# A new order for the stage in front of a selective scan: one product for rank, B and C, bias as a row, z in gaps

## The edit

One product of u with W_xproj, turned so that tokens lie on the partitions (144 columns: C, rank, B), replaces three; VectorE copies B out of it, C and rank go to CL, and TensorE transposes them into CLT. A row of ones under the rank rows in CLT, and b_dt as a row under W_dt, bring the bias into the product dt. Tap 0 of the convolution is an activation of ScalarE from the copied tile. Max(x, 0) lands in delta, the polynomial in one tile q, and VectorE subtracts it; GpSimd only forms delta times u. xnT has a tile for each batch; the z products and their gates stand between other jobs in the orders of TensorE and ScalarE. The rates take two ops. The two DRAM tensors of diagonals become one: the second batch's diagonals are written over the first's, in the second quarter of the scan instead of the first, and one clearing of 8 MB goes. The lines that go are, but for the list of jobs, those shown above.

```diff
-    JOBS = of("xi", 0) + of("z", 0) + of("xi", 1) + [("low", 0, 0), ("B", 0, 0), ("dt", 0, 0), ("C", 0, 0), ("dt", 0, 1), ("dt", 0, 2), ("low", 1, 0)]
-    JOBS += [("dt", 0, 3), ("dt", 1, 0), ("C", 1, 0), ("dt", 1, 1), ("B", 1, 0)] + of("dt", 1)[2:] + of("z", 1)
+    XI0, XI1, Z0, Z1, DT0, DT1 = of("xi", 0), of("xi", 1), of("z", 0), of("z", 1), of("dt", 0), of("dt", 1)
+    X0, X1 = ([("x", b, j) for j in range(2)] for b in range(NB))
+    C0, C1 = ([("c", b, 0)] for b in range(NB))
+    U = [("du", i, 0) for i in range(NB * MB)]
+    ORDER = [("xT", 0, 0)] + XI0[0:3] + [("xT", 1, 0)] + XI0[3:4] + XI1[0:3] + X0 + XI1[3:4] + C0 + Z0[0:1]
+    ORDER += DT0[0:1] + X1[0:1] + DT0[1:2] + X1[1:2] + DT0[2:4] + U[0:1] + Z0[1:2] + C1 + U[1:2] + DT1[0:3] + U[2:3]
+    ORDER += Z0[2:3] + DT1[3:4] + U[3:4] + Z0[3:4] + Z1[0:1] + U[4:5] + Z1[1:3] + U[5:6] + Z1[3:4] + U[6:8]
+    JOBS = [job for job in ORDER if job[0] in ("xi", "z", "x", "dt")]
...
+        e_ = [sb(f"e{i}", [P, L]) for i in range(N_E)]
...
+        square, q = [xi[:, k, 0:L] for k in range(SQ)], xi[:, SQ, 0:L]
...
+            sp.dma_start(w_dt[NS:ONES, :], io["L0_attn_W_dt"]).then_inc(ld_w2, 16)
+            sp.dma_start(w_dt[ONES:ONES + 1, :], io["L0_attn_b_dt"].unsqueeze(0)).then_inc(ld_w2, 16)
...
+                if kind == "x":
+                    for c in range(N_CH):
+                        t0 = (m * N_CH + c) * P
+                        at = c // 2 * HALF + c % 2 * XW
                         for k in range(MB):
...
+                            last = nc.tensor.matmul(o[:, at:at + XW], u[:, b, k, t0:t0 + P], w_x[:, k, :], start=(k == 0), stop=(k == MB - 1))
                     return last
                 for half in range(2):
                     cols = slice(half * HALF, (half + 1) * HALF)
                     if kind in ("xi", "z"):
                         j = m + (MB if kind == "z" else 0)
                         for k in range(KD):
...
+                            last = nc.tensor.matmul(o[:, cols], w_in[:, k, j * P:(j + 1) * P], xnT[b][:, k, cols], start=(k == 0), stop=(k == KD - 1))
                     else:
...
+                        last = nc.tensor.matmul(o[:, cols], w_dt[NS:ONES + 1, m * P:(m + 1) * P], CLT[b][NS:ONES + 1, cols], start=True, stop=True)
                 return last
...
+            def copy_xi(b, m):
+                i = b * MB + m
+                full(act, ("xi", b, m))
+                if b:
+                    act.wait_ge(conv_step, (m + 1) * (TAPS - 1))
+                nc.scalar.activation(xi[:, m, HALO:HALO + L], slot(("xi", b, m))[:], ACT.Copy).then_inc(mm_act, 1)
+                emptied(act, ("xi", b, m))
+                nc.scalar.activation(u[:, b, m, :], xi[:, m, 0:L], ACT.Identity, scale=cw[:, m, 0:1], bias=cb[:, m:m + 1]).then_inc(tap0_done, 1)
...
+            def copy_CLT(b):
+                for half in range(2):
+                    act.wait_ge(CLT_full, b * 2 + half + 1)
+                    nc.scalar.activation(CLT[b][0:NS + R, half * HALF:(half + 1) * HALF], tp[half][0:NS + R].rearrange("p n c -> p (n c)"), ACT.Copy).then_inc(CLT_copied, 1)
+            def absolute(i):
+                b, m = BLOCKS[i]
+                full(act, ("dt", b, m))
+                nc.scalar.activation(delta[:, b, m, :], slot(("dt", b, m))[:], ACT.Relu)
+                reach(act, log_step, (i - N_E) * LOGS + 1)
+                reach(act, sq_done, (i - N_E + 1) * SQ)
+                nc.scalar.activation(e_[i % N_E][:], slot(("dt", b, m))[:], ACT.Abs).then_inc(abs_done, 1)
...
+            for m in range(2):
+                copy_xi(0, m)
             copy_x(1)
...
+            copy_xi(0, 2)
+            clear()
+            convolved(0, 0)
+            copy_xi(0, 3)
+            copy_xi(1, 0)
+            for m in range(1, MB):
+                convolved(0, m)
+            copy_xi(1, 1)
+            copy_xi(1, 2)
+            convolved(1, 0)
+            convolved(1, 1)
+            copy_xi(1, 3)
+            copy_CLT(0)
+            convolved(1, 2)
+            gate(0, 0)
+            convolved(1, 3)
+            absolute(0)
+            exponential(0)
             act.wait_ge(ld_w2, 16 * N_W2)
             nc.scalar.activation(alog[:], alog[:], ACT.Exp).then_inc(rates_exp, 1)
...
+            squares(0)
+            absolute(1)
+            exponential(1)
+            squares(1)
+            absolute(2)
+            exponential(2)
+            absolute(3)
+            exponential(3)
+            squares(2)
+            copy_CLT(1)
+            squares(3)
+            absolute(4)
+            gate(0, 1)
+            exponential(4)
+            squares(4)
+            absolute(5)
+            absolute(6)
+            exponential(5)
+            squares(5)
+            exponential(6)
+            gate(0, 2)
+            squares(6)
+            absolute(7)
+            gate(0, 3)
+            gate(1, 0)
+            exponential(7)
+            squares(7)
+            for m in range(1, MB):
+                gate(1, m)
...
+            def take_x(b, j):
+                job = ("x", b, j)
+                full(dve, job)
+                reach(dve, CLT_full, 2 * b)
+                src = slot(job)[:].rearrange("p (k n) -> p k n", k=2)[:, :, 0:2 * XW].rearrange("p k (c n) -> p k c n", c=2)
+                cs = slice(j * N_CH, (j + 1) * N_CH)
                 for s in range(QD):
...
+                    to = mem["B"][:, cs, (b * QD + s) * NS:(b * QD + s + 1) * NS]
+                    nc.vector.tensor_copy(to.rearrange("p (k c) n -> p k c n", c=2), src[:, :, :, NS + R:XW])
+                nc.vector.tensor_copy(CL[:, cs, :].rearrange("p (k c) n -> p k c n", c=2), src[:, :, :, 0:NS + R]).then_inc(CL_copied, 1)
+            def softplus(i):
                 b, m = BLOCKS[i]
...
                 dve.wait_ge(e_done, i + 1)
...
+                reach(dve, delta_done, i)
+                nc.vector.scalar_tensor_tensor(out=q, in0=e_[i % N_E][:], scalar=LOG1P_ROOT, in1=e_[i % N_E][:], op0=ALU.subtract, op1=ALU.mult).then_inc(log_step, 1)
                 for k, (_, height) in enumerate(LOG1P_QUADS):
                     dve.wait_ge(sq_done, i * SQ + k + 1)
                     dve.wait_ge(log_step, i * LOGS + k + 1)
...
+                    nc.vector.scalar_tensor_tensor(out=q, in0=square[k], scalar=LOG1P_SCALE ** 2 * height, in1=q, op0=ALU.add, op1=ALU.mult).then_inc(log_step, 1)
+                dve.wait_ge(log_step, (i + 1) * LOGS)
+                nc.vector.tensor_tensor(delta[:, b, m, :], delta[:, b, m, :], q, ALU.subtract).then_inc(delta_done, 1)
...
+            def negate_rates():
+                dve.wait_ge(rates_exp, 1)
+                for b in range(NB):
+                    to = mem["rates"][:, :, b * QD * NS:(b + 1) * QD * NS].rearrange("p k (h n) -> p h k n", h=QD)
+                    last = nc.vector.tensor_scalar(to, alog[:].rearrange("p (h k) n -> p h k n", h=QD), -1.0, None, ALU.mult)
+                last.then_inc(rates_done, 1)
+            dve.wait_ge(ld_v, 16)
+            for m in range(MB):
+                convolve(0, m)
+            for m in range(MB - 1):
+                convolve(1, m)
+            take_x(0, 0)
+            take_x(0, 1)
+            convolve(1, 3)
+            take_x(1, 0)
+            softplus(0)
+            take_x(1, 1)
+            softplus(1)
+            copy_du(0)
+            softplus(2)
+            copy_du(1)
+            softplus(3)
+            negate_rates()
+            softplus(4)
+            copy_du(2)
+            copy_du(3, (0,))
+            softplus(5)
+            copy_du(3, (1,))
+            softplus(6)
+            copy_du(4)
+            softplus(7)
+            for i in range(5, NB * MB):
                 copy_du(i)
+        @block.gpsimd
+        def _(pool):
+            pool.wait_ge(xT_full, NB * TA)
+            for i, (b, m) in enumerate(BLOCKS):
+                pool.wait_ge(delta_done, i + 1)
+                reach(pool, duT_full, 2 * (i - 1))
+                nc.gpsimd.tensor_tensor(du[i % 2], delta[:, b, m, :], u[:, b, m, :], ALU.mult).then_inc(du_done, 1)
...
+            def next_diagonal(n):
+                sp.dma_start(diagonal(mem["diag_dram"][bass.ds(n, 1), :]), mem["B"][:, BB - DIAG:BB, bass.ds(QD * NS + n, 1)],
+                             allow_slow_non_contiguous=True).then_inc(mem["diag_out"], 16)
+            def loads(at, opening=False, last=False):
                 quarter, b, turn = at.quarter, at.b, at.turn
                 for n in range(BODY):
...
                     else:
                         sp.wait_ge(in_full, at.tiles + QM * (n - N_C) + QM + IN_FREE)
                     state_n = bass.ds(turn * BODY + n, 1)
...
+                    block_rows = mem["diag_dram"][state_n, 0:P * DIAG * P].rearrange("a (p c t) -> p (a c) t", p=P, c=DIAG)
                     sp.dma_start(B_diag[n % N_C][:], block_rows).then_inc(row_in[n % N_C], 16)
...
+                    if quarter == 1 and not (opening and n < N_C):
```

(148 more changed lines are left out.)

137 lines of the change are left out of this document (32 added, 105 removed).

## The program it belongs to

```python
xz = xn @ W_in                                # xn: normalised x;  W_in 256 x 1024
xi, z = jnp.split(xz, 2, axis=-1)             # 512 + 512
u = jax.nn.silu(causal_conv4(xi) + conv_b)    # 4 taps, each channel by itself
x_dbl = u @ W_xproj                           # 512 x 144: rank 16, B 64, C 64
dt_r, Bm, Cm = x_dbl[..., :16], x_dbl[..., 16:80], x_dbl[..., 80:]
delta = jax.nn.softplus(dt_r @ W_dt + b_dt)
A = -jnp.exp(A_log)
# scan over t, for 512 channels x 64 states:
h = h * jnp.exp(delta[:, :, None] * A) + (delta * u)[:, :, None] * B_t[:, None, :]
y = jnp.einsum('bdn,bn->bd', h, C_t)
# then (y + u * D) * silu(z) @ W_out, residual, the other parts
```

## Where the time went without the edit

| | |
|---|---|
| median of 3 runs | 1765.57 us (1765.24 to 1771.44) |
| the profiled execution, its span | 1760.26 us, 1758.5 us |
| end of the stage in front of the scan (last copy into duT starts at 172.24 us; first instruction of the scan stage) | 173.8 us |
| first softplus op on VectorE, L562 | 82.1 us |
| VectorE: tap 0 (L528); softplus's first op alone (L562); three steps alone (L566) | 0.81; 1.21 to 1.23; 3.88 us |
| VectorE: eight ops for the rates (L573); two copies into duT (L554) | 5.22; 1.28 us |
| one table load of ScalarE | 1.28 us |
| busy in the whole span: TensorE, VectorE, ScalarE, GpSimd | 92%, 85%, 78%, 75% |

### Profiler output for the unedited kernel

How to read it: one execution, slowest core, us unless ns; L and a number is a source line. 1 busy time by engine, 2 the same in 40 slices (tenths; PEclk the granted TensorE clock), 3 DMA queues, 4 the chain that set the end, 5 groups by cost and what they waited for, 6 DMA issues and landing times. The chain is left out here.

```text
span 1758.5 us, 34311 instructions
## 1 busy us (share of the span) xinstructions
PE 1622.3 (92%) x11556; PEld 1379.9 (78%) x11556; DVE 1495.5 (85%) x1234; ACT 1362.8 (78%) x2382; POOL 1313.4 (75%) x601
## 2 busy tenths in 40 slices
PE   7968999999999999999999998999999989998995
PEld 3424898888899888889888888988888857776683
DVE  7586899999999999999999999999999455554366
ACT  3556999999989999999999999999999043332242
POOL 0053899999989999999999999999999112221533
PEclk9968899999999999999999999999999999998998
DMA  9741555454644444454444445444444464000564
GB/s 301 214 7 55 165 142 150 139 147 143 184 134 141 150 141 145 148 163 136 149 139 146 144 146 162 144 142 147 140 149 142 144 198 148 0 1 16 170 205 126
DMA packets 204331, 244.51 MB, mean 139 GB/s; under 512 B 80211, under 2 KB 166447, under 8 KB 203967
## 3 DMA queue, kind: packets, MB, share of 16 engines
q1 hardware_dynamic: 184735, 217.86, 41.6%
q10 hardware_dynamic: 16416, 16.78, 2.9%
q0 software_dynamic: 3072, 8.39, 1.5%
HBM read 199.46 MB, written 42.50 MB: 138 GB/s over the span
## 5 line engine op out<-in xcount | busy, mean ns | idle before, releaser
L940 POOL TENSOR_TENSOR prod<-x,C_all 128x1024 f32<-128x1024 f32 x496 | 1173.9, 2416 | 28.2 <-DVE x L861 26.8
L861 DVE TENSOR_TENSOR_SCAN x<-decay,inp 128x1024 f32<-128x1024 f32 x512 | 1140.7, 2272 | 17.7 <-PE inp L775 8.3
L744 ACT ACTIVATE inT<-duT,B_now 128x256 f32<-128x256 f32 x1536 | 640.1, 496 | 21.3 <-PE inp L775 13.5
L784 PE MATMUL yT<-ident,prod 128*128 128x128 f32 x4096 | 549.3, 277 | 47.3 <-DVE duT L876 6.9
L750 ACT ACTIVATE decay<-delta,rates_now 128x1024 f32<-128x1024 f32 x512 | 557.6, 1137 | 2.6 <-DVE x L861 2.6
L784 PEld LDWEIGHTS yT<-ident,prod 128*128 128x128 f32 x4096 | 448.6, 141 | 105.6 <-POOL prod L940 95.7
L770 PE MATMUL inp<-ident,inT 128*128 128x128 f32 x3072 | 428.7, 276 | 18.5 <-ACT inT L744 10.1
L770 PEld LDWEIGHTS inp<-ident,inT 128*128 128x128 f32 x3072 | 346.8, 142 | 45.4 <-DVE x L861 23.7
L775 PE MATMUL inp<-B_diag,duT 128*128 128x128 f32 x2048 | 314.4, 276 | 0.9 <-DMA C_all<-C_dram 0.9
L775 PEld LDWEIGHTS inp<-B_diag,duT 128*128 128x128 f32 x2048 | 270.7, 193 | 1.3 <-DMA C_all<-C_dram 1.3
L1121 POOL TENSOR_TENSOR p<-p,den 128x1232 f32<-128x1232 f32 x16 | 36.0, 2249 | 117.2 <-DVE den L1085 117.2
(11 more groups left out here) (183 smaller groups left out, 1166.4 us busy)
## 6 DMA issues: line engine op xcount, KB each, us to landing
C_all<-C_dram SPq DMA_DIRECT2D x256, 512.0 KB, 3.9
B_diag<-diag_dram SPq DMA_DIRECT2D x256, 128.0 KB, 3.6
diag_dram<-duT ACTq DMA_DIRECT2D x2, 8192.0 KB, 26.3
xs_dram<-zero SPq DMA_DIRECT2D x2, 2944.0 KB, 17.4
eo_dram<-eo SPq DMA_DIRECT2D x46, 128.0 KB, 2.2
xs<-xs_dram SPq DMA_DIRECT2D x22, 256.0 KB, 3.4
sz_dram<-sz SPq DMA_DIRECT2D x8, 512.0 KB, 2.6
sz_q<-sz_dram SPq DMA_DIRECT2D x4, 1024.0 KB, 6.9
```

What stands on the lines that cost most here:

```text
L744: last = nc.scalar.activation(inT[n % N_T][:, c, :], chunks(quarter)[:, c, :], ACT.Identity, scale=B_now[s][:, c, col:col + 1])
L784: last = nc.tensor.matmul(yT[:, c, k * P:(k + 1) * P], prod[i % N_PROD][:, c * P:(c + 1) * P], mem["ident"][:], start=start and c % 2 == 0 ...
L861: nc.vector.tensor_tensor_scan(state[i % N_STATE][:], decay[i % N_DECAY][:], bank(at, i)[:], 0.0, ALU.mult, ALU.add).then_inc(scan_done, 1)
L940: nc.gpsimd.tensor_tensor(prod[i % N_PROD][:], state[i % N_STATE][:], C_all[n % N_C][:], ALU.mult).then_inc(prod_done, 1)
```

## Timing with the edit

Run time went down by 1.7%.

The changed kernel took 1735.20 us (median of 4 runs, 1732.93 to 1738.13) against 1765.51 us before (1765.24 to 1771.44): 30.3 us less, ratio 0.9826 with a 95% interval of 0.9809 to 0.9842. The profiled execution took 1738.13 us, its span is 1736.3 us.

The account below looks back on a forecast made before the run. The stage before the scan, filled by no engine, delays everything later. Fill to 68 us, blocks about 61, copies and rates 4, GpSimd slowing, end about 5: stage end 145 instead of 174, so 1737 us, range 1723 to 1750.

Parts of the forecast that it names:

- No engine fills it, each waits in turn: First 174 us: work passes from TensorE through ScalarE, VectorE and GpSimd and back; GpSimd's subtraction waits 126.5 us for VectorE.
- TensorE sheds 30 us: Stage before the scan: the fused product, estimated at 16 us, replaces 47 us of products with u and for B.
- First softplus at 68 us instead of 82: Stage before the scan: the fill reaches the first softplus at about 68 us instead of 82.
- z in gaps leaves less for the end: Stage before the scan: z in gaps leaves less for its end, for more ScalarE table loads of 1.28 us each.
- A block of 7.6 us plus up to 2 for GpSimd: Each of VectorE's eight blocks: polynomial 5.1, subtraction 1.2, copies 1.3 us, plus up to 2 us of slowing by GpSimd.
- The rates in about 1 us: VectorE in the stage before the scan: the rates shrink from 5.22 to about 1 us.
- The end in about 5 us: End of the stage before the scan: the last delta times u, transposes and copies add about 5 us.
- The sum: Fill, eight blocks, other copies and rates, GpSimd slowing and end: stage ends at 138 to 152 us, taken as 145.
- The scan keeps its pace: Scan: moving the second diagonals' writes to the next quarter costs nothing; VectorE is busy 275.67 and 275.51 of 280 us.
- The feared stall of the third quarter: Scan, part of the strongest opposing case: second-quarter diagonal writes stall the third's first loads, eating the gain, ending at 1772 us.
- ScalarE and VectorE lock together: Part of the same opposing case: new fixed orders (three squares, one q) lock both engines, eating the gain, ending at 1772 us.

## Review

### Why the prediction was right

The forecast was 1737 us (1723 to 1750) and the time 1735.2 us.

**The main cause.** Everything after the stage in front of the scan waits for it, and the stage became shorter because VectorE waits less in it. Its work stayed (119.8 us busy before, 117.7 after), but its waits fell from 54.0 to 26.9 us, and the stage ended at 144.6 instead of 173.8 us. Up to the first softplus op VectorE waits for TensorE's products and what ScalarE makes of them; behind it VectorE sets the pace and after the change waits for only 3.0 us in eight blocks. Two parts of the change matter most. With the first batch's z products and gates alone put back into the fill (the stretch up to the first softplus op), the stage ended 15.2 us later (kernel 1749.9 us). With the fused products repeated, so that 22.0 us of the TensorE time saved came back, it ended 19.6 us later (1753.0 us). With the subtraction alone back on GpSimd it ended 4.9 us later (1740.1 us). All three together cost 40.9 us (1774.0 us, against 1764.7 us for the kernel before beside it), so they act one after the other. That is more than the 29.2 us gained; the last paragraph of this part comes back to it.

**"No engine fills it, each waits in turn": held for the kernel before.** Up to the first softplus op TensorE was busy for 69.2 of 82.1 us, in the eight blocks behind it VectorE for 65.0 of 80.9 us. What counted was whose waits these were. GpSimd waited 126.5 us for VectorE before and 122.1 us after, and that cost nothing; 86.9 and 77.0 us of it are only the time before its first block, so the 126.5 us that the prediction quotes say little. ScalarE works more than before, 102.0 us against 89.3.

**TensorE sheds 30 us: a little over-sized.** The estimate of 16 us for the fused products came out at 17.9, and the transposes of C and rank, which the sum left out, at 2.1: 47 us became 20. How much of this arrives depends on the order. In the old order the products cut from 47 to 21.8 us, by leaving out part of their contraction, shortened the stage by only 6.6 us (some 9 without a delay of 2.6 us that arose ahead of them in that execution). VectorE's waits fell by 10.3 us, but its work grew by 3.7 us beside GpSimd; and TensorE itself stood 8.98, 5.92 and 8.96 us at transposes of delta times u that wait for GpSimd and VectorE, with the next product dt behind them.

**First softplus at 68 us instead of 82: it was 70.84.** The direction was right and the size 3 us off, but the prediction gave the 68 us without a term for what shortens the fill. Much of it is the z products: in the old order TensorE made them between the two batches' xi and VectorE idled 12.8 us at 40.6 us. Moved alone in the old kernel, the first batch's z brought the first softplus forward by 12.1 us and the end by 8.4 (1754.1 us): part came back in table loads and in a wait of 6.3 us for ScalarE's exponential in the last block.

**z in gaps leaves less for the end: held, but it was not all.** The prediction booked z only there; the fill was where it paid more. At the end VectorE had waited 6.55 us for the last transposes, which TensorE began at 171.60 us behind two products z, though GpSimd had its last product ready at 167.84 us. After the change the end took 5.6 us instead of 10.8. No run moved the second batch's z alone, so its share of these 5.2 us is not shown.

**A block of 7.6 us plus up to 2 for GpSimd: it was typically 8.8.** The subtraction on VectorE took 1.23 us as estimated. With it gone from GpSimd, the three steps of the polynomial ran at 3.89 us in every block (29.4 us for all 24 steps, 35.3 before); with it back there they took 5.84 in most blocks. So the move freed more VectorE time than it cost: 117.7 us busy with the subtraction, 120.3 without. The remaining 1.2 us is the first op, 2.40 us beside GpSimd's delta times u instead of 1.22; over all eight blocks this slowing adds up to 6.9 us (16.7 us for the eight ops). The Trainium skill, "SBUF — State Buffer", section "SBUF: two separate sides", says that a VectorE op with two SBUF inputs and a GpSimd op that reads SBUF take a shared port pair in turn, each for its whole length. The trace agrees: GpSimd's op ended at 88.58 us (86.22 + 2.36), and the first op, begun at 87.26, ended at 89.66, 1.08 us behind it.

**The rates in about 1 us: mis-sized.** The two ops took 2.66 us, against 5.22 for eight.

**The end in about 5 us: held.** From the end of the last subtraction to the end of the stage it was 5.6 us; before, the last polynomial ended at 163.0 us and the stage at 173.8.

**The sum: its errors cancel.** The stage was to end at 145 us and ended at 144.6. The fill took 2.8 us more than the forecast; from the first softplus op to the end it took 73.8 us where 77 were left for it. So the agreement to 0.4 us is partly luck. The upper end of the sum, with 2 us of slowing in each of eight blocks, is also 154 us and not the 152 given; the forecast does not hang on it.

**The scan keeps its pace: held.** Its first operation came 30.1 us earlier and its last 30.3, with the diagonals written in the second quarter at 275.21 of 280 us of VectorE busy. The feared stall of the third quarter did not come; nor did ScalarE and VectorE lock together: ScalarE waited 4.0 us in all for the three squares to come free.

**What stays open.** Tap 0 on ScalarE, the rates in two ops and the single clearing were not tried alone. Repeating the fused products gives TensorE's time back, not the old products in their old places. With all three parts undone the changed kernel's stage is 11.7 us longer than that of the kernel before. VectorE waits 29.7 us there for the fused products, all 144 columns of which must be ready before the first dt, where the old order made rank first in 7.04 us. That this coarseness is the whole difference was not tried.

### What to carry to other kernels

Find the engine that sets the pace of a stage and list its waits; a job that nobody needs yet (here z) does its harm where it stands ahead of that engine's next input, and in a gap it costs table loads and what waits for them. Cutting work on another engine pays only as far as the order lets the freed time arrive: 25 us less of products brought 6.6 us in the old order (some 9 without a chance delay), and 22 us more of them cost 19.6 us in the new one. Work moved off GpSimd onto VectorE can lower VectorE's busy time, when both read SBUF.

### What the runs showed of the hardware

- VectorE's copies out of PSUM were not slowed by GpSimd: two took 1.28 us while it ran (at 86.06 us), and 1.29 us alone (at 172.24 us in the kernel before). A GpSimd op can be the one that waits: with the subtraction back on GpSimd, delta times u, begun at 88.13 us, took 3.20 us instead of 2.35, as VectorE's first softplus op ran until 89.13 us.
- Bias as a row in the product made two ScalarE ops a block cheaper: with a bias by partition they took 1.11 us, without it 1.01. The Trainium skill, "ScalarE: Activation LUTs", section "What ACT_TABLE_LOAD costs", gives some 93 ns for each such pointer operand; the trace agrees with 0.10 us.
- With z in the fill, TensorE's later products ran at a lower granted clock: 0.50, the 1.2 GHz level, between 100 and 120 us, behind a stretch of 20 us in which it was busy 17.01; the changed kernel has 0.80 there. The same 400 matmuls of the stage took 124.81 us of busy time instead of 115.17. VectorE was busy 19.27 of those 20 us, so this stretch was not on the path; ahead of the first softplus op a lower clock was, for 1.3 us: the fused product for which VectorE waited took 6.98 us at 0.59 instead of 5.72 us at 0.72. The windows with z in the fill:

```profile
80.00:100.00 20.00, 17.01 (x77) 12.29 (x76) 14.40 (x15) 18.45 (x20) 2.35 (x1) 0.76 0.55 3
100.00:120.00 20.00, 16.65 (x37) 8.75 (x38) 19.27 (x18) 14.38 (x15) 5.76 (x3) 0.50 0.06 13
```
